# Running 24 expert tiles behind the last projection, while the last token group is routed, in one program block

### What is the reference?

```python
x = x + tanh(g_xattn[0]) * cross_attention(layernorm(x), ctx)      # 16 heads of 128, 64 context rows
h = layernorm(x).reshape(-1, 256)
routing = softmax(h @ gate_w.T + gate_b) + expert_bias
topk_w, topk_idx = top_k(routing, 2)
for e in range(8):
    g, u = split(h @ w_gate_up[e].T, 2)
    out = out + (silu(g) * u) @ w_down[e].T * comb[:, e:e + 1]     # comb: topk_w at its two experts, else 0
x = x + tanh(g_ffn[0]) * out
```

### Which lines change?

A count after six groups (`EARLY = 6`) tells how many full tiles of 128 rows each region already has: at least 16 for each choice. The change makes early tables for 24 such tiles (16 of the first choice, 8 of the second) from these counts, in the last attention steps; the remaining 54 tiles get tables of their own (`regions_left`, `tables_b`), made when the last group is routed. The tiles keep the same total of 78. Their buffers move to the area of the attention's first product weights and into `work`, so that the first loads can start when the last of those products is done. The two program blocks become one. TensorE does the gate product of tile 0 ahead of the last projection, and the transposes, the logits and the positions of the last group behind tiles 4, 5 and 9; VectorE, ScalarE and GpSimd do the parts of that routing between tiles too, GpSimd the scatter behind the output of tile 9. SyncE stores all 16 zero tails, two behind each load of tiles 16 to 23. The zero row of the padding is stored early, and each residual store waits for the one before.

```diff
+        EARLY = 6
+        A0, A1 = 16, 8
+        TA = A0 + A1
+        TB = TF - TA
+        SEG_A = ((0, 0, A0), (1, A0, TA))
+        SEG_B = ((1, 0, TC - A1), (0, TC - A1, TB))
+        LAST_ROWS, LAST_T, LAST_LOGITS, LAST_POSITIONS, LAST_SCATTER = 3, 4, 5, 9, 9
...
 SyncE
+                sp.wait_ge(s_taba, TAB_A)
+                sp.wait_ge(s_scat, 16 * 2 * J * EARLY)
+                sp.wait_ge(s_xm, 2 * Q * G)
+                for t in range(U):
+                    load(t, t, None)
                 store_x1(G - 1)
+                for t in range(U, TA):
+                    load(t, t % U, t // U)
+                    if t >= TA - NR // 2:
+                        sp.wait_ge(s_tail, 1)
+                        for _ in range(2):
+                            tail(tails)
+                            tails += 1
+                sp.wait_ge(s_tab, TAB_B)
+                sp.wait_ge(s_tailz, 16 * (NR + 1))
+                sp.wait_ge(s_scat, 16 * 2 * TILES)
+                with nc.sync.Fori(TA // U, TF // U) as k:
...
 GpSimd
+                pool.wait_ge(s_xst, 16 * EARLY)
+                for t in range(TF):
+                    if t in (AFTER_FIRST, AFTER_SECOND):
+                        landed(t)
+                    if t == TA:
+                        pool.wait_ge(s_xst, 16 * G)
+                    add_outputs(t)
+                    if t == LAST_SCATTER:
+                        route_scatter(pool, G - 1)
...
 ScalarE
+                for t in range(TA):
+                    tile(t, t, t == 0, False)
+                    if t == LAST_T:
+                        route_high(act, G - 1)
+                        route_rows_copy(act, G - 1)
+                    if t == LAST_LOGITS + 1:
+                        route_exp(act, G - 1)
...
 VectorE, in the attention steps
+                    if u == Q * G - 1:
+                        tile_experts(tab_a, tables_a, 0, SEG_A)
+                        tile_starts(tab_a, tables_a, 0, SEG_A, None)
+                        tile_rows(tab_a, tables_a, 0, SEG_A)
...
+                    if q == 1 and g == G - 1:
+                        regions(tab_a, 0)
+                        regions_early(tab_a)
...
 VectorE, the tiles
+                for t in range(TA):
+                    tile(t, t, t, False)
+                    if t == 0:
+                        route_stats(dve, r)
+                    if t == LAST_ROWS:
+                        route_rows_first(dve, r)
+                    if t == LAST_T + 1:
+                        route_low(dve, r)
+                    if t == LAST_LOGITS + 1:
+                        route_shift(dve, r)
+                    if t == LAST_LOGITS + 2:
+                        route_weights(dve, r)
+                    if t == LAST_POSITIONS - 1:
+                        route_choice(dve, r, 0)
+                    if t == LAST_POSITIONS:
+                        route_choice(dve, r, 1)
+                    if t == LAST_POSITIONS + 1:
+                        route_places(dve, r)
+                        dve.tensor_copy(tail_i[:], count[:]).then_inc(s_tail, 1)
+                        regions(tab_b, P - 1)
+                    if t == LAST_POSITIONS + 2:
+                        regions_left(tab_b)
+                    if t == LAST_POSITIONS + 3:
+                        tile_experts(tab_b, tables_b, TA, SEG_B)
+                    if t == LAST_POSITIONS + 4:
+                        tile_starts(tab_b, tables_b, TA, SEG_B, ahead[:, :, 1:E + 1])
+                    if t == LAST_POSITIONS + 5:
+                        tile_rows(tab_b, tables_b, TA, SEG_B)
+                    if t == LAST_POSITIONS + 7:
+                        factors(tables_b, TA, TB)
...
 TensorE
+                def last_route(t):
+                    if t == LAST_T:
+                        route_transposes(pe, G - 1)
+                    if t == LAST_LOGITS:
+                        route_logits(pe, G - 1)
+                    if t == LAST_POSITIONS:
+                        route_positions(pe, G - 1)
...
                         product(g_ps, 0, e[i], i).then_inc(s_gate, 1)
+                        if first and i == 0:
+                            project(Q * G - 1, range(J))
...
+                        if fixed:
+                            last_route(t)
...
+                probs_t(Q * G - 1)
                 project(Q * G - 2, range(J))
-                route_positions(pe, G - 2)
-                probs_t(Q * G - 1)
-                pe.wait_ge(s_posr, G - 1)
-                head_outputs(Q * G - 1)
-                project(Q * G - 1, range(J))
-
-                route_transposes(pe, G - 1)
-                route_logits(pe, G - 1)
-                route_positions(pe, G - 1)
...
+                pe.wait_ge(s_pta, Q * G)
                 rows_t(0, 0, 1)
+                head_outputs(Q * G - 1)
+                route_positions(pe, G - 2)
+                pe.wait_ge(s_posr, G - 1)
+                pe.wait_ge(s_fsp, 9 * E)
+                for turn in range(TA // U):
+                    tiles(turn * U, turn + 1, True, False)
+                pe.wait_ge(s_tab, TAB_B)
+                with nc.tensor.Fori(TA // U, TF // U) as k:
```

More of the change, by code:

```diff
@@ L355, in bass_flamingo_gated_block, with tables_in @@
         tail_i = sb("tail_i", [P, NR], I32)
[L357 to L367, removed]
+        def tables_in(area, tiles):
+            words = 2 * tiles * E
+            assert words + 4 * tiles <= area.shape[-1]
+            past, pick = (area[:, i * tiles * E:(i + 1) * tiles * E].rearrange("p (t e) -> p t e", t=tiles) for i in range(2))
+            return past, pick, *(area[:, words + i * tiles:words + (i + 1) * tiles] for i in range(4))
+        tables_a = tables_in(xt_hi[0][:].rearrange("p k n -> p (k n)").bitcast(F32), TA)
+        tables_b = tables_in(work[:, HU * GT:HU * GT + 2 * HP * GT], TB)
         s_small = sem("router_constants_loaded")
@@ L469, in route_rows_copy, with rows_ps, small_ps @@
             act.activation(row[1][:, :, 0:D], row[0][:, :, 0:D], ACT.Copy).then_inc(s_row1, 1)
+        def rows_ps(r):
+            return tr_ps if r < G - 1 else banks[:, 0:2, :]
+        def small_ps(r, positions):
+            return banks[:, 6 if r < G - 2 or (r == G - 2 and not positions) else 3 if r == G - 2 else 7, :]
         def route_transposes(pe, r):
@@ L658, in link, with take_m, halves @@
             eng.wait_ge(sem_, chain[0])
-        with nc.Block() as block:
[L663 to L670, removed]
+        at_m = 0
+        def take_m(words):
+            nonlocal at_m
+            at_m += words
+            assert at_m <= 2 * MNW
+            return mn[:, at_m - words:at_m]
+        def halves(words, chunks):
+            return take_m(words // 2).bitcast(F16).rearrange("p (c n) -> p c n", c=chunks)
+        xg = [take_m(ROW) for _ in range(U)]
+        xg_hi, xg_lo = ([halves(KC * P, KC) for _ in range(2)] for _ in range(2))
+        silu_s = take_m(F)
+        inter = take_m(NF * P)
+        it_hi, it_lo = ([halves(NF * P, NF) for _ in range(2)] for _ in range(2))
+        assert U * D <= HU * GT
+        ys = [work[:, i * D:(i + 1) * D] for i in range(U)]
+        s_xg = [sem(f"tile_rows_loaded{i}") for i in range(U)]
+        s_yo = [sem(f"tile_output_stored{i}") for i in range(U)]
+        s_zin = sem("inter_padding_zero")
+        s_fac = sem("tile_factors_step")
+        FAC_A, FAC = 7, 14
+        TAB_A = 22 + E
+        TAB_B = 21 + E
+        s_gt = sem("tile_transposed")
+        s_gth = sem("tile_high_ready")
+        s_gtl = sem("tile_low_ready")
+        s_gate = sem("gate_done")
+        s_up = sem("up_done")
+        s_si = sem("silu_ready")
+        s_in = sem("inter_ready")
+        s_it = sem("inter_transposed")
+        s_ith = sem("inter_high_ready")
+        s_itl = sem("inter_low_ready")
+        s_dn = sem("down_done")
+        s_ys = sem("tile_output_ready")
+        x_ps, g_ps, u_ps, i_ps, y_ps = (banks[:, i, :] for i in (2, 3, 4, 5, 6))
+        with nc.Block() as block:
             @block.sync
@@ L907, in _, with high, inner_high, tile @@
                 probs_copy(Q * G - 1)
+                def high(t, i):
+                    act.wait_ge(s_gt, t + 1)
+                    act.activation(xg_hi[i % 2], x_ps[:, 0:KC * P].rearrange("p (k n) -> p k n", k=KC), ACT.Copy).then_inc(s_gth, 1)
+                def inner_high(t, i):
+                    act.wait_ge(s_it, t + 1)
+                    act.activation(it_hi[i % 2], i_ps[:, 0:NF * P].rearrange("p (c n) -> p c n", c=NF), ACT.Copy).then_inc(s_ith, 1)
+                def tile(t, i, first, last):
+                    if not first:
+                        act.wait_ge(s_in, t)
+                    act.wait_ge(s_gate, t + 1)
+                    act.activation(silu_s, g_ps[:, 0:F], ACT.Silu, scale=t_sc[0][:, bass.ds(t, 1)]).then_inc(s_si, 1)
+                    if not first:
+                        inner_high(t - 1, i - 1)
+                    if not last:
+                        high(t + 1, i + 1)
```

(127 more changed lines are left out.)

244 lines of the change are left out of this document (67 added, 177 removed).

### What did one profiled run look like?

How to read it: one execution, slowest core, us unless ns; L and a number is a source line. 1 busy time by engine, 2 the same in 40 slices (tenths; PEclk the granted TensorE clock), 3 DMA queues, 4 the chain that set the end, 5 groups by cost and what they waited for, 6 DMA issues and landing times. The chain is left out here.

```text
span 903.9 us, 21002 instructions
## 1 busy us (share of the span) xinstructions
PE 795.4 (88%) x7117; PEld 591.5 (65%) x7118; DVE 633.1 (70%) x1315; ACT 461.0 (51%) x1533; POOL 394.4 (44%) x468
## 2 busy tenths in 40 slices
PE   4787899799999999999999988403999999999995
PEld 4355577567676777767677767301777777777774
DVE  5878879788878879788789775363555555555553
ACT  1485476567675867767676754101333333333331
POOL 2011324464654455345546545440444444444444
PEclk9799899899999999999999998755999999999998
DMA  8908311011021020030120110242244443444431
GB/s 273 292 1 268 118 33 30 2 40 65 2 69 36 2 98 7 2 103 2 40 66 1 37 48 1 71 122 65 49 80 70 76 73 66 70 70 73 74 68 20
DMA packets 58779, 60.59 MB, mean 67 GB/s; under 512 B 8912, under 2 KB 52560, under 8 KB 58704
## 3 DMA queue, kind: packets, MB, share of 16 engines
q1 hardware_dynamic: 41824, 41.13, 16.0%
q0 software_dynamic: 14304, 16.87, 10.7%
q10 hardware_dynamic: 2576, 1.60, 0.7%
HBM read 36.28 MB, written 25.13 MB: 68 GB/s over the span
## 5 line engine op out<-in xcount | busy, mean ns | idle before, releaser
L1497 POOL DMA_INDIRECT out<-big x78 | 121.1, 1552 | 167.2 <-DVE big L1559 157.2
L1339 PE MATMUL banks<-mn,big 128*128 128x256 f16 x1536 | 181.5, 276 | 8.2 <-DVE big L1032 8.2
L1301 PE MATMUL banks<-xt_hi,mn 128*128 128x512 f16 x512 | 164.2, 393 | 21.5 <-DVE big L1032 15.9
L854 ACT ACTIVATE big<-big,nmax 128x64 f32<-128x64 f32 x512 | 170.1, 337 | 8.6 <-DVE nmax L1019 8.6
L1339 PEld LDWEIGHTS banks<-mn,big 128*128 128x128 f16 x1536 | 151.8, 99 | 34.0 <-issue 9.0
L1613 PE MATMUL banks<-big 128*128 x936 | 166.9, 315 | 3.5 <-DVE big L1551 3.5
L1527 ACT ACTIVATE big<-banks,t_sc 128x352 f32<-128x352 f32 x78 | 43.2, 554 | 168.3 <-PE banks L1613 168.2
L842 ACT ACTIVATE big<-banks 128x1024 f16<-128x1024 f32 x64 | 64.9, 1014 | 120.7 <-PE banks L1301 120.7
L1555 DVE TENSOR_TENSOR big<-banks,big 128x384 f16<-128x384 f32 x78 | 43.5, 558 | 106.3 <-ACT big L1521 106.3
L1613 PEld LDWEIGHTS banks<-big 128*128 128x128 f16 x936 | 91.0, 98 | 41.0 <-issue 4.8
L779 POOL TENSOR_TENSOR big<-big,rinv 128x1024 f32<-128x1024 f32 x32 | 60.9, 1903 | 129.0 <-DVE rinv L1026 128.5
(11 more groups left out here) (197 smaller groups left out, 1249.4 us busy)
## 6 DMA issues: line engine op xcount, KB each, us to landing
big<-expert_rows SPq DMA_DIRECT2D x78, 129.0 KB, 2.1
big<-in_w_gu_t SPq DMA_DIRECT2D x8, 704.0 KB, 7.2
out<-x_res SPq DMA_DIRECT2D x8, 512.0 KB, 3.0
x_res<-in_x SPq DMA_DIRECT2D x7, 512.0 KB, 8.5
big<-in_wq_t SPq DMA_DIRECT2D x4, 512.0 KB, 11.0
ctx_t_s<-in_ctx_t SPq DMA_DIRECT2D x8, 256.0 KB, 2.8
ctx_s<-in_ctx SPq DMA_DIRECT2D x8, 256.0 KB, 3.4
big<-in_wo SPq DMA_DIRECT2D x1, 2048.0 KB, 14.7
```

The lines of the kernel that those rows point to most:

```text
L854: e = act.activation(one, one, ACT.Exp, bias=nmax[:, i:i + 1], accum_out=rsum[:, i:i + 1])
L1301: mm = pe.matmul(xo_ps[:, hh, :], w[:, kc, h, :], r[:, kc, :], start=(n == 0), stop=(n == 3 * KC - 1))
L1339: mm = pe.matmul(acc[:, j, :], o[:, hh, j * P:(j + 1) * P], w[:, h, :], start=(h == 0 and n == 0 and j % 2 == 0), stop=(h == H - 1 and n = ...
L1497: pool.indirect_dma_start(out_rows, bass.IndirectOffsetOnAxis(ap=xg[i][:, D + 1:D + 2].bitcast(I32), axis=0), ys[i], None, bounds_check=B ...
```

### What were the times without the change?

| What | Value |
| --- | --- |
| Median of three runs | 906.48 us (904.0 to 910.63) |
| The profiled execution | 905.69 us, span 903.9 us |
| Granted TensorE clock, mean | 0.95 |
| PE, TensorE matmul | 795.4 us busy, 88% |
| DVE, VectorE | 633.1 us busy, 70% |
| ACT, ScalarE | 461.0 us busy, 51% |
| POOL, GpSimd | 394.4 us busy, 44% |
| The longest wait of PE for the first tile's rows | 25.6 us |

### What was expected?

A serial chain was taken to bound the kernel where the change acts, TensorE the tiles afterwards. Gap 47.5 us less 13.5 us of costs gives 34, plus some 4 us from filled waits, 38 us: 868 us, range 856 to 882.

### Faster or slower?

Change in run time: -3.1%.

The changed kernel takes 879.27 us (median of four runs, 875.95 to 882.48) against 906.88 us for the kernel before, here also a median of four; the ratio is 0.9687, 95% interval 0.9654 to 0.9719. It is faster by 27.6 us. The spans of the two profiles differ as much: 903.9 and 876.4 us.

A forecast was written before the change was run, and what follows sets the result against it.

The forecast's parts named there:

- the gross gain: Between the last projection's end and the first gate product: 24 tiles fill TensorE's idle gap, gaining 47.5 us.
- TensorE's own last routing: Between the tiles: the last group's routing and transposes on TensorE now stand there, costing 2 to 3 us.
- the waits of logits and positions: Between tiles: TensorE's last logits wait for VectorE's split, its positions for the second choice, about 2 us each.
- VectorE's larger pieces: Between tiles: the larger pieces of VectorE's some 25 us of routing, tables, statistics and factors cost perhaps 4 us together.
- a net gain of 1 us: Last attention steps: early tables cost about 3 us, filling the projection's waits gives some 4 us back.
- the projection's waits would be filled: At the projection, ahead of the tiles: some 4 us come back from its waits being filled.
- VectorE's busy share in the tiles: In the tiles: VectorE is busy 56.5% of the time, leaving 1.5 us free in each tile's 3.42 us.
- the strongest way to the other side: Early tiles: scatter holds outputs and loads, tails queue on SyncE, TensorE's clock falls; near 915 us, slower 0.02.

### Why the prediction had the cause right and the size 11 us too good

The forecast was 868 us, in a range of 856 to 882 us, faster with a chance of 0.94; 879.27 us were measured. Direction and range held, and the gain came out at 27.6 us instead of 38 us.

**The main cause.** The kernel is faster because 24 expert tiles fill the time in which TensorE had waited for the last group's routing. The forecast took that gap, 47.5 us from the end of the last projection (577.0 us) to the first gate product (624.46 us), as the gross gain. That is shown: with one program block, the same tables and the same tile order, but all routing ahead of the first tile, the kernel took 903.39 us (ratio 0.9967 to the kernel before), and with the overlap 879.27 us (ratio 0.9687). The rest of the change, one block instead of two and the early tables with it, is worth 0.3% in sum.

**Where the rest went.** Of the 47.5 us, the profiles keep 27. The gate products of the same tiles in both traces show where the other 20.5 us were given back (starts and differences in us):

| Stretch of TensorE | Before | After | Difference |
| --- | --- | --- | --- |
| End of the last projection | 577.0 | 582.7 | +5.7 |
| From there to tile 1's gate product | 52.3 | 1.8 | -50.5 |
| Tile 1 to tile 5 | 13.1 | 14.5 | +1.4 |
| Tile 5 to tile 8 (the last group's logits) | 10.0 | 16.6 | +6.6 |
| Tile 8 to tile 9 | 3.8 | 3.5 | -0.3 |
| Tile 9 to tile 10 (its positions) | 3.6 | 5.6 | +2.0 |
| Tile 10 to tile 17 | 23.8 | 24.6 | +0.8 |
| Tile 17 to tile 19 (a late load) | 6.9 | 14.2 | +7.4 |
| Tile 19 to tile 21 | 6.6 | 6.6 | 0.0 |
| Sum: tile 21's gate product, 697.0 and 670.1 | | | -26.9 |

The forecast's 38 us miss these 27 by 11 us, in two parts. From tile 1 to tile 21 it had charged 10.5 us (TensorE's own last routing 2.5, the waits of logits and positions 4, VectorE's larger pieces 4), and 17.9 us were lost, 7.4 of them at a late load that stood in no term. That the others make 10.5 us again is luck: the logits cost far more than forecast, the rest less. The remaining 3.7 us were lost ahead of tile 1: the last projection ended 5.7 us later where a net gain of 1 us was forecast, and 3.0 us of that came back, as the stretch behind it won 50.5 us and not only the gap's 47.5.

**A step that failed: the attention's end.** The forecast charged 3 us for the early tables and credited 4 us because the projection's waits would be filled, a net gain of 1 us. The last projection ended 5.7 us later instead (3.5 to 4.4 us in three other profiles of the same code). Tile 0's gate product, moved ahead of it, is not the reason: in the run with one block and all tile work behind the routing the projection ended at 582.51 us, as late as with the overlap. It waits for VectorE's split of the last head outputs, and that begins 5.7 us later too, in the kernel before behind ScalarE and now without a pause behind VectorE's own steps (the kernel before, then the changed one):

```profile
567.31 2.48 DVE L1032 TENSOR_TENSOR big<-banks,big 128x512 f16<-128x512 f32 x4 [3.46 <-ACT big L868]
```
```profile
572.98 2.48 DVE L1176 TENSOR_TENSOR big<-banks,big 128x512 f16<-128x512 f32 x4
```

The filling happened (the transposes and a gate product do run earlier), but the work added to VectorE was sized wrong and stood in the wrong place. The forecast had only counted VectorE's busy share in the tiles, not that in the last attention steps: 9.72, 8.09 and 8.52 us busy in the three 10 us windows from 540 us, where it had been 5.84, 7.02 and 4.08 us before, 9.4 us more. TensorE's longest single wait there, 4.5 us, was for masked scores that stood behind five tiny steps (the tiles' scales) on VectorE. Moving those five away took that wait off, and a wait of 4.1 us for logits appeared; moving the early tables as well let the projection before begin 4.8 us earlier, and yet the last one began at 575.49 us, as in the changed kernel's 575.61 us, since the first tile's rows (a wait of 4.0 us) and the positions (2.7 us) then came late. Those two trials took 875.27 us and 877.69 us, ratios 0.9653 (0.9637 to 0.967) and 0.969 (0.9677 to 0.9703); neither is clearly faster than the changed kernel. So the loss is shown to come without the tile work and to stay in the main when these steps are moved; that VectorE's whole chain of tables, choices, factors (the scales of each early tile) and positions is its cause is read from the traces, as no run took the chain off VectorE or put TensorE's order there back.

**The logits: mechanism right, size a third of the cost.** The forecast said that the last group's logits and positions would each wait about 2 us for VectorE. The positions cost 2.0 us. The logits' wait itself was 2.6 us, but the stretch cost 6.6 us: behind the wait the granted clock averaged 0.83 over 600 to 610 us and a product of six matmuls took up to 1.97 us instead of 1.06 us, and VectorE came late once more two tiles on (1.44 us). With the logits and positions moved one and two tiles back, that stretch took 11.3 us instead of 16.6 us and the kernel 870.76 us (ratio 0.9606, 0.9586 to 0.9626), by the ratios some 7 us better; 6.2 us of it were won between tile 1 and tile 24.

**The load: named, but not in the sum.** The forecast gave GpSimd's scatter, held outputs and late loads as the strongest way to the other side, at 915 us with a chance of 0.02, and put nothing of it into the sum. It happened once and mildly: the eight scatters in a row held the output of tile 10 until 14 us behind that of tile 9, tile 18 loads into tile 10's buffer, and TensorE waited 4.2 us for its rows and then ran at a mean granted clock of 0.71 between 650 and 660 us, in all 7.4 us. With the eight scatters spread over eight outputs that wait was gone and the kernel took 872.84 us (ratio 0.9639, 0.9617 to 0.9662); SyncE's tails, which the forecast had blamed beside it, were issued as before, so they are not needed to explain it. But only 3 us of the 7.4 us came back in that stretch, because VectorE's 4 us of factors for the later tiles then held the same tile; that they did is read from the trace. Spread scatters and later logits together took 870.67 us, no better than later logits alone. That step failed because such losses were put at all or nothing; between them lies the case that one wait of some microseconds, with the clock behind it, is paid once.

**The clock.** Ahead of each fall of the granted clock in the tiles TensorE had stood still: 2.6 us before the products of tile 6, which took 1.28 and 1.97 us, and 4.16 us before the next products of tiles 17 and 18, which took 1.94 and 1.89 us, all instead of 1.06 us. The Trainium skill, "TensorE: Matmul & The Clock Gate", section "What's actually happening", says that half rate is the default state and activity lifts it; the traces agree, in that products behind these stops ran at about half the rate and then at the full one again.

### What carries over to other kernels?

Work moved into an idle stretch is worth the length of the stretch less what it delays, and here the delays sat on the engines that feed the bottleneck: before such a move, add up the feeding engine's busy time window by window where the new steps go, also ahead of the gap, not only in the stretch that is filled. A product that needs another engine's result should stand a whole tile behind the step that makes it, because the same order within a tile cost the wait here and, at the logits, a slower clock behind it. A burst of DMA issues on a queue that also frees the buffers of a ring is paid when the ring runs out, here eight tiles later, so look for it there.

### What did the runs show of the hardware that was not expected?

Tiny VectorE steps took six to eight times as long beside GpSimd's weight split. From the timeline of the changed kernel, VectorE first (lines 1414 to 1418, 128 partitions by 8 values), then GpSimd (line 672):

```profile
544.40 0.17 DVE L1414 TENSOR_SCALAR tile_scales<-f_inv 128x8 f32<-128x8 f32 x1
...
544.48 1.35 DVE L1415 TENSOR_SCALAR tile_scales<-f_scale 128x8 f32<-128x8 f32 x1
...
545.75 0.15 DVE L1416 TENSOR_TENSOR tile_scales<-f_inv 128x8 f32<-128x8 f32 x1
...
545.93 1.33 DVE L1417 TENSOR_TENSOR tile_scales<-tile_scales,f_inv 128x8 f32<-128x8 f32 x1
...
547.30 1.48 DVE L1418 TENSOR_SCALAR tile_scales<-tile_scales,consts 128x8 f32<-128x8 f32 x1
```
```profile
544.45 1.36 POOL L672 TENSOR_TENSOR big<-big,f_scale 128x704 f32<-128x704 f32 x1 [1.57 <-DVE f_inv L646]
545.88 1.36 POOL L672 TENSOR_TENSOR big<-big,c_one 128x704 f16<-128x704 f32 x1
547.32 1.43 POOL L672 TENSOR_TENSOR big<-big 128x704 f16<-128x704 f32 x1
```

Each slow step ends within 0.05 us of a GpSimd instruction's end, and the one that fell on the change from one to the next took 0.15 us. In the kernel before, the five steps took 0.16 to 0.23 us each; here they took 4.4 us together (544.40 to 548.78 us). Moved away from the split they took 0.16 to 0.23 us again, and two steps of the early tables that then ran beside it took 2.46 us instead of 0.55 us. The Trainium skill, "SBUF — State Buffer", section "SBUF: two separate sides", says that VectorE and GpSimd share a pair of ports as an exclusive lock, which VectorE takes in a two-port mode, or with two inputs in SBUF against a GpSimd instruction that reads SBUF, and that the later one stands still for the whole of the other's instruction; this trace agrees for the slow step with two such inputs (line 1417, 1.33 us). In which mode the two slow steps with one tensor as input (lines 1415 and 1418) ran, no trace here shows.

The same code did not start its last projection at the same time in every profile, for a reason that stays open: 575.61 us in the changed kernel, and 573.46, 574.33 and 573.88 us in three trials that had edited nothing ahead of it. Differences under 2 or 3 us in that stretch can't be laid to an edit from one profile each.
